# Context transposes on both sides of the first scores, and the value product one step later

**Profile.** The page is one execution under the profiler, slowest core; times in us unless marked ns, Lnnn a source line. Parts: engine busy times, 40 slices in busy tenths (PEclk is TensorE's granted clock), DMA queues, the critical chain, the costliest instruction groups (busy, mean ns, idle before and its releaser), DMA issues.

```text
span 3661.9 us, 65049 instructions
## 1 busy us (share of the span) xinstructions
PE 3412.0 (93%) x21016; PEld 2127.9 (58%) x21017; DVE 1867.6 (51%) x3576; ACT 1588.6 (43%) x3366; POOL 1435.5 (39%) x1336
## 2 busy tenths in 40 slices
PE   2699999999999999999999999999389999999998
PEld 1466766667666666666666666675254444444443
DVE  4756565565656656556565665655672222222222
ACT  2455555555555545555555555554002222222222
POOL 1234334344343434434344343433414444444444
PEclk9899999999999999999999999999679999999999
DMA  4000000000000000000000000000125565665431
GB/s 155 14 22 14 18 16 24 22 13 18 14 27 18 17 19 14 18 26 17 18 13 18 26 17 18 14 16 10 43 60 109 125 171 123 170 155 123 75 72 31
DMA packets 115773, 173.12 MB, mean 47 GB/s; under 512 B 18065, under 2 KB 66815, under 8 KB 115507
## 3 DMA queue, kind: packets, MB, share of 16 engines
q0 software_dynamic: 30000, 63.66, 9.2%
q1 hardware_dynamic: 79203, 93.41, 9.1%
q10 hardware_dynamic: 6304, 12.58, 0.9%
HBM read 129.61 MB, written 48.35 MB: 49 GB/s over the span
## 4 chain that ended last, share of the span: by engine, by line
PE 81%; DVE 6%; issue 3%; DMA 3%; POOL 2%; ACT 2%; SPq 0%; POOLq 0%; DVEq 0%; ACTq 0%
PE ps_k L1406 13%; PE ps_s L1601 11%; PE ps_a L1350 10%; PE ps_a L1458 9%; PE ps_a L1375 7%; PE ps_w L1436 7%; PE ps_s L1450 7%; PE ps_a L1549 4%; PE ps_k L1623 3%; PE ps_w L1623 3%; DMA out<-o_tile,scatter_now 2%; PE ps_a L1502 2%; PE ps_w L1570 2%; POOL rk L677 1%; ACT kn L892 1%
## 5 line engine op out<-in xcount | busy, mean ns | idle before, releaser
L664 POOL TENSOR_TENSOR probs<-probs,p_inv 100x722 f32<-100x722 f32 x256 | 355.1, 1391 | 751.2 <-DVE p_inv L1101 751.2
L1406 PE MATMUL ps_k<-wk_sb,ctxT 128*128 128x512 f16 x2304 | 584.8, 381 | 0.0
L858 ACT ACTIVATE probs<-ps_s,s_bias,rq 100x361 f32<-100x361 f32 x512 | 333.2, 654 | 394.5 <-DVE s_bias L1094 393.6
L1601 PE MATMUL ps_s<-w_ring,xT_tile 128*128 x1056 | 491.7, 608 | 0.0
L1458 PE MATMUL ps_a<-pT,ctx 128*128 128x400 f16 (+1 forms) x2304 | 412.2, 333 | 37.7 <-DVE ctxT L1020 37.7
L1436 PE MATMUL ps_w<-wo_sb,oT 128*100 128x512 f16 x1536 | 378.0, 383 | 1.2 <-DVE oT L1111 1.2
L755 POOL DMA_INDIRECT out<-o_tile,scatter_now x132 | 211.2, 1600 | 412.8 <-issue 283.3
L1105 DVE SCALAR_TENSOR_TENSOR pT<-ps_a,pT 128x400 f16<-128x400 f32 (+1 forms) x384 | 207.5, 568 | 316.5 <-ACT pT L868 316.4
L1450 PE MATMUL ps_s<-kT,qT 128*100 128x361 f32 x1024 | 357.3, 470 | 3.4 <-ACT probs L858 3.4
L1310 DVE TENSOR_SCALAR g_min<-ps_s 128x256 f32<-128x256 f32 x132 | 56.1, 425 | 594.4 <-PE ps_s L1601 594.4
L674 POOL TENSOR_SCALAR k_se<-k_ss,epsk 128x12 f32<-128x12 f32 x128 | 41.4, 324 | 790.8 <-DVE k_ss L1135 673.5
(11 more groups left out here) (212 smaller groups left out, 5250.5 us busy)
## 6 DMA issues: line engine op xcount, KB each, us to landing
w_ring<-in_L_ffn_w_gate SPq DMA_DIRECT2D x32, 512.0 KB, 4.5
w_ring<-in_L_ffn_w_up SPq DMA_DIRECT2D x32, 512.0 KB, 5.5
w_ring<-in_L_ffn_w_down SPq DMA_DIRECT2D x32, 512.0 KB, 6.6
ctx_whole<-in_ctx SPq DMA_DIRECT2D x32, 256.0 KB, 2.7
x_in<-in_x SPq DMA_DIRECT2D x32, 200.0 KB
x1xn<-in_x SPq DMA_DIRECT2D x32, 200.0 KB
out<-x1xn SPq DMA_DIRECT2D x32, 200.0 KB
xn_rows<-x1xn SPq DMA_DIRECT2D x32, 200.0 KB
```

The source lines that it names most:

```text
L664: pool.tensor_tensor(pr, pr, p_inv[:, parity, 2 * hp:2 * hp + 2].unsqueeze(2) .broadcast_to([SQ, 2, SK]), ALU.mult).then_inc(probs_ready, 1)
L858: act.activation(probs[:, (l - lag) % 2, h, :], ps_s[0:SQ, j, 0:SK], ACT.Exp, bias=s_bias[:, hp, j:j + 1], scale=rq[:, g, h, r:r + 1], acc ...
L1406: last = mm(ps_k[:, t, :], ctxT16[:, slot, CC * xp + c, 128 * t:128 * t + 128], wk16[:, l % NG, c, W_HALF[wp], :], start=(c == 0 and (xp, ...
L1601: last = mm(ps_gu[:, r, :], xT_tile[:, r, c, :], wr[:, ds(w + c * 2 * F, 2 * F)], start=False, stop=(c == MC - 1))
```

**Starting point.**

| | before |
| --- | --- |
| median of three runs | 3660.35 us |
| the profiled execution: its time, its span | 3663.66 us, 3661.9 us |
| TensorE busy over the span | 3412.0 us, 93% |
| TensorE busy from 80 to 2540 us (attention loop) | 2382.32 of 2460 us, granted clock 0.99 |
| TensorE busy from 2560 to 3660 us (experts) | 1001.36 of 1100 us, granted clock 0.94 |
| VectorE, ScalarE, GpSimd busy | 1867.6, 1588.6, 1435.5 us |
| one score matmul, mean (L1450) | 470 ns |
| value product (L1549) in the chain that ended last | 4% of the span |

**Task.**

```python
def block(x, ctx, ...):
    q = (layernorm(x) @ Wq)           # 16 heads of 128
    k, v = ctx @ Wk, ctx @ Wv
    attn = softmax(rmsnorm(q, gq) @ rmsnorm(k, gk).T / sqrt(128))
    x = x + tanh(g_xattn) * ((attn @ v) @ Wo)
    h = layernorm(x)
    logits = h @ gate_w.T + gate_b    # 32 experts, the best 4, softmax over them
    y = sum over the best 4 of weight * expert(h)   # clipped SwiGLU, 512 -> 256 -> 512
    return x + tanh(g_ffn) * y
```

**Patch.** Three things move; no operation is added or taken away.

- The transposes of a new context, two banks one behind the other after the first scores, are made one ahead of the first scores (`scores(0)`) and one behind them.
- VectorE's rest of the first context bank goes ahead of the maxima of the first scores; that of the second stays behind them. ScalarE keeps its order.
- The value product of a unit, last in its step, becomes part of the next step, behind the first group of raw keys. The transpose of the first head's keys, first in a step before, goes behind it.

```diff
@@ VectorE
+                fresh = ctx_batch(s, l, 3)
+                if fresh:
+                    rest_of_ctxT(fresh[0], 0)
                 if s.unit(l - 2):
 
                     dve.wait_ge(rq_ready, NG * p + (l - 2) % NG + 1 if l > 1 else NG * p)
@@
                 found = x_batch(s, l)
                 if found:
                     rest_of_x(found[0])
-                found = ctx_batch(s, l, 3)
-                if found:
-                    rest_of_ctxT(found[0])
+                if fresh:
+                    rest_of_ctxT(fresh[0], 1)
@@ TensorE
-            def transpose_ctx(batch):
+            def transpose_ctx(batch, c):
                 pe.wait_ge(ctx_loaded, 32 * (batch + 1))
-                for c in range(CC):
-                    bank = next_bank()
-                    for t in range(KT):
-                        last = transpose(bank[:, 128 * t:128 * t + KROWS[t]],
-                                         ctx_whole[0:KROWS[t], t, 128 * c:128 * c + 128], KROWS[t])
-                    last.then_inc(a_full, 1)
+                bank = next_bank()
+                for t in range(KT):
+                    last = transpose(bank[:, 128 * t:128 * t + KROWS[t]],
+                                     ctx_whole[0:KROWS[t], t, 128 * c:128 * c + 128], KROWS[t])
+                last.then_inc(a_full, 1)
@@
+                def values():
+
+                    g = (l - 4) % NG
+                    if s.place == "first":
+                        pe.wait_ge(w_split, 2 * NG + 2 * g + 1)
+                    bank = next_bank("both", mix_use[0])
+                    for h in range(GH):
+                        for c in range(CC):
+                            for wp, mp in TERMS:
+                                last = mm(bank[:, SQ * h:SQ * h + SQ], wv16[:, g, c, W_HALF[wp], D * h:D * h + D],
+                                          mixT16[:, mp, c, SQ * h:SQ * h + SQ],
+                                          start=(c == 0 and (wp, mp) == TERMS[0]),
+                                          stop=(c == CC - 1 and (wp, mp) == TERMS[-1]))
+                                if h == 0 and c == 0 and (wp, mp) == TERMS[0] and g == NG - 1:
+                                    last.then_inc(ctx_free, 1)
+                    last.then_inc(a_full, 1)
+                    value_use[0] = lo_uses.count
@@
-                transpose_keys(0)
                 if l % NG == 0 and s.cur:
                     pe.wait_ge(a_drained, lo_uses.at(ctx_use[0]))
                 raw_keys(0, 0)
+                if s.unit(l - 4):
+                    values()
+                transpose_keys(0)
                 raw_keys(0, 1)
                 raw_keys(1, 0)
                 transpose_keys(1)
@@
+                fresh = ctx_batch(s, l, 3)
+                if fresh:
+                    transpose_ctx(fresh[1], 0)
                 if s.unit(l - 2):
                     scores(0)
                 found = x_batch(s, l)
                 if found:
                     transpose_x(*found)
                     x_use[0] = lo_uses.count
-                found = ctx_batch(s, l, 3)
-                if found:
-                    transpose_ctx(found[1])
+                if fresh:
+                    transpose_ctx(fresh[1], 1)
                     ctx_use[0] = lo_uses.count
                 if s.unit(l - 3):
                     for c in range(CC):
                         mix_context(c, probs_use[0])
-                    mix_use = lo_uses.count
+                    mix_use[0] = lo_uses.count
                 if s.unit(l - 2):
                     scores(1)
-                if s.unit(l - 3):
-                    g = (l - 3) % NG
...
-                    bank = next_bank("both", mix_use)
...
-                    value_use[0] = lo_uses.count
```

**Estimate beforehand.** The prediction took TensorE to bound the kernel in the attention loop. From 3660 us it took 35 us and 13 us, giving 3612 us as likeliest, between 3594 and 3634 us 8 times in 10.

**Outcome.** New time over old: 0.9865, so faster.

| | before | after |
| --- | --- | --- |
| median | 3660.02 us (four runs) | 3610.22 us (four runs, 3608.89 to 3614.34) |
| ratio, 95% interval | | 0.9865, 0.9848 to 0.9883 |
| profiled execution, span | 3661.9 us | 3607.1 us |
| TensorE busy over the span | 3412.0 us, 93% | 3389.4 us, 94% |
| granted clock, mean | 0.977 | 0.978 |

The change takes 49.8 us off. The clock is the same in both and the number of matmuls too (21016), so what went is time in which TensorE did nothing. Busy time fell as well, by 22.6 us: a part of that standing still had been counted as busy, as the distances further down show.

The account below looks back on a forecast made before the run.

Parts of the forecast that it names:

- TensorE sets the pace of the loop: Attention loop: TensorE is nearly never idle and bounds the kernel, so only its gaps there can be won.
- The context part: First mix product of each context step waits for VectorE's drain of the second context transpose; 1.1 us times 32, about 35 us.
- a rest of some 0.3 us: Wait ahead of the mix that may stay in context steps where VectorE is already behind with the residual.
- One bank drained during the first scores, the other during the first half of the mix: Context steps after the change: when the two context banks would be drained; no separate size.
- The value part: Value product waits for the last mix rest; up to 128 gaps of 0.16 us, 20 us, counted as 13 us.
- steps with routing work: Steps where VectorE has routing work at the value product: nothing won there; 13 us counted out of up to 20 us.
- The raw-key group fills the gap: Ahead of the value product: raw keys close the 0.16 us gap, kn being ready at 1584.96, before the scores end at 1585.96.
- The way to the other side: Second key transpose waits 0.5 us for the value bank in 128 steps: 64 us lost, about 3690 us; slower overall: 0.04.

Follow-up runs that it names:

- context part alone: Context transposes split and VectorE's first rest moved, value product left last in its step, against the kernel before the change: 3630.56 us, ratio 0.9929.
- value part alone: Only the value product moved into the next step, context transposes and rests as before, against the kernel before the change: 3633.36 us, ratio 0.9938.

**Why the prediction was right.**

It said 3612 us, between 3594 and 3634; the measured time is 3610.22 us, against 3660.02 before. That the sum came out within 2 us is in part luck: one of its terms was too large by about as much as the other was too small.

The main cause: in the attention loop TensorE did nothing at two places of the step while VectorE finished draining a PSUM bank, and the change puts work of TensorE that was ready into both places. The kernel with the context part alone took 26 us less than the one before, the kernel with the value part alone 23 us less, and both together 49.8 us less. No matmul fell away, the granted clock was 0.977 before and 0.978 after, and in the trace the two stretches shrink by 0.92 us in 32 steps and by 0.15 us in the mean of 128, 48 us.

- *TensorE sets the pace of the loop, so closed gaps count in full.* Right. The stretches of the step that the change doesn't touch kept their lengths to 0.01 us.
- *The context part: the mix waits for VectorE's drain of the context banks; worth 1.1 us in 32 steps, 35 us.* Right in its mechanism and too large: 0.92 us a step, 29 us in the trace and 26 us by the kernel that has this part alone. The mis-sized step is that a rest of some 0.3 us would stay only where VectorE is behind with the residual. It stays in both kinds of context step (30 waits, 9.3 us together): in the other kind ScalarE is still draining the queries when the first context bank is full, so it rounds the bank 0.6 us late and VectorE gets it late.
- *One bank drained during the first scores, the other during the first half of the mix.* Right for the second, half right for the first: ScalarE rounds that bank during the scores, but VectorE's rest of it comes just behind them, from 1.4 us after their start on, and the mix waits for its end. That is the 0.3 us that stays.
- This needs both engines, which the sum took for granted. With TensorE's transposes split as in the change and VectorE's first rest left behind the maxima, the kernel took 37 us more than the change, 3644.34 us, since the mix then started 1.09 us later in each context step. What pays is VectorE's order; TensorE's only makes it possible.
- *The value part: a gap of 0.16 us a step, hidden from the idle column; 20 us, less 7 us for steps with routing work, 13 us.* The mechanism was right, the size too small: 23 us by the kernel with this part alone (16 to 29 by its interval), 19 us in the regular steps of the trace. The gap was taken from one ordinary step. In five of eight steps it was worth 0.16 or 0.17 us. In one of eight VectorE was later with the mix, the values started 1.59 us after the scores and not 1.37, and 0.38 us were won; the forecast had no term for the 0.22 us beyond its gap, 3.5 us in all. In two of eight steps, those in which VectorE picks the experts before it drains the value bank, nothing was won, as forecast: the second key transposes start 4.8 us after the scores in both kernels. But 32 steps of 0.16 us are 5 us and not 7.
- *The raw-key group fills the gap, as its keys are ready.* Right. With the value product moved to the next step but ahead of that group, the values started 1.37 us after the scores again and the kernel took 3626.55 us, 20 us more than the change.
- *The way to the other side: a value bank that comes back 0.5 us late in every step.* It didn't. In the ordinary steps VectorE takes it up 3.73 us after the scores began, 3.72 before, because ScalarE comes to it only behind an exponential that itself waits for the maxima. The product has become later by 0.5 us (1.86 us after the scores instead of 1.37) and the drain not at all.

The hidden gap has a plain reason. The idle column puts 6.0 us on the value product, while the starts show a gap in nearly every step. The Trainium skill, "Perfetto Trace Analysis", section "Tensor Engine Instruction (MATMUL, LD_WEIGHTS)", says that a matmul's reported end is computed from its size and not observed. This trace agrees: four score matmuls end 1.38 us after their start by the record, yet other matmuls regularly start 1.22 us after it, so up to 0.16 us of standing still lies under the modelled end. It counts as busy: with the gaps closed, TensorE's busy time fell from 3412.0 to 3389.4 us for the same 21016 matmuls.

The weight loads show such a gap too large: they waited 77.5 us in 124 steps, 0.62 us each, for a gap of 0.18 us in the mean by the starts. The Trainium skill, "TensorE: Matmul & The Clock Gate", "Part 2: What happens when you issue a matmul", says that the next weights are loaded while a matmul runs; here the loads of the raw keys begin 0.3 us ahead of their first matmul (1554.70 against 1555.00 us in the kernel after), so a part of what they wait costs nothing.

**What to carry to other kernels.**

On a saturated TensorE, look at each place where a product follows directly on another engine's drain of its input or its bank, and ask which ready group of matmuls could stand between; 0.65 us of raw keys were enough for some 20 us in 128 steps. When one unit is split in two on the engine that fills banks, move the drain on the engine that empties them as well, or nothing is won: with TensorE's order alone changed, VectorE took up a bank 1.7 us after ScalarE had rounded it, since the maxima stood ahead in its own order. Measure the gap from start to start over all steps, kind by kind, and against the shortest distance that the same pair shows, and not from one step or from the idle column.

**What the runs showed of the hardware that had not been expected.**

- TensorE's distances repeat to 0.01 us over more than a hundred steps: groups of nine, six and three 512-column fp16 matmuls, each with its weight load, take 1.94, 1.29 and 0.65 us from start to start, at a granted clock of 1.00 from 300 to 2300 us (2.4 GHz), and 48 of 200 columns take 4.12 us. Eight steps take the same time within 0.02 us in twelve pairs.
- One step of the kernel before, and one of the kernel after, has a single gap of 2 to 3 us on TensorE with no wait on another engine. Before, the distance from the value product to the next transposes is 4.12 us there, for 1.07 in the others; after, the gap stands ahead of the raw keys. It is the step in which the program's loop of seven pairs, which runs twice (`Fori`), begins its second turn. With what follows from it, that step is 4.7 us too long before and 2.4 us after, and it is 4.7 us too long with the context part alone, 2.2 with the value part alone: so the later value product takes some 2 us off there too, which the 48 us above leave out. What makes the gap was not tried.

```profile
PE ps_k L1409 <- issue: 2.1, 1, 2.1
```
